# The order of gathers and accumulating additions in the last group of a mixture-of-experts layer

## The chip, the cores and the metric

The kernel runs on one core of one Trainium2 chip. The metric is the device time of one execution in microseconds, as the median of several runs; lower is better. Next to it stands one profiled execution, whose trace is read here.

## What is computed

A small vision and text model: 32 images are cut into 36 patches each, embedded, and joined to 128 text tokens, so each of 32 batches has 164 tokens of 192 numbers. Two attention blocks and one feed-forward block follow, and last a mixture-of-experts layer. This last one matters here. Cut to it:

```python
xg = x.reshape(G, S, D)                      # 8 groups of 656 tokens
probs = softmax(xg @ w_router)
gate, idx = top_k(probs, 2)
# each expert takes at most C = 205 tokens of a group, first choices first
expert_in  = einsum('gsec,gsd->egcd', dispatch, xg)
h          = relu(einsum('egcd,edf->egcf', expert_in, wi))
expert_out = einsum('egcf,efd->egcd', h, wo)
out        = einsum('gsec,egcd->gsd', combine, expert_out)
h = h + out
```

## The kernel before

All activations stay in on-chip memory (`h`, 82 rows by 64 tiles by 192). The first block of the program computes everything up to the router's logits, batch by batch. The second block is the expert layer, and is the one that the change touches. It works through 8 groups of 8 tiles (`G`, `GT` = 8), each group with 8 experts (`E`), each expert with 208 slots as two tiles of 104 rows.

The route of a group's data is as follows. POOL **scatters** the normalized rows of the group into a DRAM array `slots_in` by 16 indirect DMAs (L544), one group ahead. SyncE **loads** each expert's slots (L1372). TensorE turns them (`turn`, L1477), multiplies them up (`up`, L1487) and down (`down`, L1507), in the order turn of expert e+2, up of e+1, down of e. ScalarE copies each result out of the PSUM. For groups 0 to 6 it writes the result to a DRAM array `slots_out` (L1609). Afterwards POOL **gathers** from there, by 16 indirect DMAs (L1425), the rows that each token needs: 8 tiles for the first choice of expert (k = 0), 8 for the second (k = 1), in two halves of 4 tiles. VectorE **combines** them half by half (L1551, L1557) as soon as a half's eight gathers have landed, and SyncE **stores** the half (L1383). The gathers of group g-1 run while group g is computed.

The last group (7) goes another way, so that nothing is gathered after it. SyncE first stores the group's unchanged `h` rows to `out` (L1391) and loads `slot_meta`, the output row and the gate of each slot (L1393). ScalarE's `down` writes y scaled by the gate (L1602). POOL's `add_rows(e)` (L1432 to L1442) adds the expert's two tiles to `out` by two indirect DMAs with accumulation (L1438). I call these two a pair, and pair e that of expert e. What holds a pair back:

```python
pool.wait_ge(y_taken, E * (G - 1) + 2 * e + 2)
if e:
    pool.wait_ge(y_added[1 - e % 2], 32 * ((e + 1) // 2))
```

That is, ScalarE must have written expert e's y, and the pair of expert e-1 must have landed. The y tiles are two (`y[e % 2]`), so ScalarE writes expert e's only when the pair of expert e-2 has landed:

```python
wait(act, y_out[e % 2], 64 * g)
wait(act, y_added[e % 2], 32 * (e // 2))
```

POOL's order in the last group is written out by hand in `gather` (L1412 to L1430) and behind it: the 16 gathers of group 6 in four runs of four (half 0 k 0, half 0 k 1, half 1 k 0, half 1 k 1), pair 0, 1, 2 or 3 behind each run, and then pairs 4 to 7 (L1462). At the end POOL waits until all additions have landed (L1465), SyncE until all stores have (L1406), and ScalarE until the `slots_out` writes have (L1628).

Of the kernel before, what the change touches and what calls it, by code (L numbers as in the profile page):

```python
# [34 lines left out]
E, TOPK = 8, 2  # L35
G = 8
GT = NT // G
# [53 lines left out]
def program(nc, patchesT, txt, tok_w, tok_bias, tok_b, wq, wk, wv, wo, anchor_w, anchors, lam,  # L91
# [175 lines left out]


    full = {n: sem(f"{n}_in_psum") for n, _, _ in USES if n not in ("q0", "q1")}
    taken = {n: sem(f"{n}_taken") for n, _, _ in USES if n != "q1"}  # L270
    for late, early in (("k0", "q0"), ("k1", "q1")):
        full[early] = full[late]
# [61 lines left out]
    def wait(eng, s, value):  # L334
        if isinstance(value, int) and value <= 0:
            return
        eng.wait_ge(s, value)

    def wait_apart(eng, s, value):


        if not isinstance(value, int):
            value = eng.snap(value)
            eng.wait_ge(consts_in, CONSTS)
        wait(eng, s, value)
# [98 lines left out]
    def route_second(dve, g0, g1, before):  # L444

        V = nc.vector
        link, step = linker(dve, before + R_START)
        p, a, _, _, _ = route_views(g0, g1)
        c0, c1 = GCOLS * g0, GCOLS * g1
        link(V.scalar_tensor_tensor(out=p, in0=a, scalar=-2.0, in1=p, op0=ALU.mult, op1=ALU.add))  # L450
        route_best(link, 1, g0, g1)
        link(V.tensor_tensor_scan(r_scan[:, c0:c1], con[0:HT, C_RESET:C_RESET + c1 - c0], r_sel[:, c0:c1], 0.0,
                                  ALU.mult, ALU.add))
        link(V.tensor_tensor(r_before[:, c0:c1], r_scan[:, c0:c1], r_sel[:, c0:c1], ALU.subtract))
        assert step[0] == before + R_BEFORE, step[0]
# [60 lines left out]
    def group_rstd(pool, g):  # L516

        wait(pool, xg_var, g + 1)
        nc.gpsimd.tensor_tensor(g_rstd, g_var, con[0:HT, C_HALF:C_HALF + GT], ALU.pow).then_inc(xg_rstd, 1)  # L519

    def scatter_ready(pool, g):

        if isinstance(g, int) and g == 0:
            pool.wait_ge(routed, ROUTED_FIRST)
        else:
            wait(pool, xg_made, g + 1)
        wait(pool, scattered, 256 * g)
        src = to_slot[:, g, :] if isinstance(g, int) else to_slot[:, bass.ds(g, 1), :].rearrange("p a n -> p (a n)")
        nc.gpsimd.tensor_copy(to_slot_g[:, :], src).then_inc(to_copied, 1)

    def scatter(pool, g, first=0, last=TOPK * GT):

        if not isinstance(g, int):
            pool.wait_ge(consts_in, CONSTS)
        wait(pool, to_copied, g + 1)
        if isinstance(g, int) and g == 0:
            pool.wait_ge(xg_made, 1)
        for n in range(first, last):
            if isinstance(g, int) and g == G - 1 and n == GT:

                pool.wait_ge(scattered, 256 * g + 128)
                nc.gpsimd.tensor_copy(xg[:, :, D + 1], gate[:, g, 1, :]).then_inc(to_copied, 1)
                pool.wait_ge(to_copied, G + 1)
            nc.gpsimd.indirect_dma_start(  # L544
                out=slots_in, out_offset=bass.IndirectOffsetOnAxis(ap=to_slot_g[:, n:n + 1], axis=0),
                in_=xg[:, n % GT, :], in_offset=None, bounds_check=ALL_SLOTS - 1,
                oob_is_err=False).then_inc(scattered, 16)
# [806 lines left out]
    def group_loop(eng, body):  # L1354

        body(0, True, False)
        with eng.Fori(1, G - 2) as g:
            body(g, True, True)
        body(G - 2, True, True)
        body(G - 1, False, True)  # L1360

    with nc.Block() as blk:
# [45 lines left out]
        @blk.gpsimd  # L1408
        def _(pool):
            P = nc.gpsimd  # L1410

            def gather(g, between=()):  # L1412

                for n in range(2):
                    wait(pool, y_out[n], 64 * g + 64)

                wait(pool, combined, 2 * g)
                src = from_slot[:, g, :] if isinstance(g, int) else from_slot[:, bass.ds(g, 1), :].rearrange("p a n -> p (a n)")
                P.tensor_copy(from_slot_g[:, :], src).then_inc(from_copied, 1)
                wait_apart(pool, from_copied, g + 1)  # L1420
                for half in range(2):
                    for k in range(TOPK):
                        for t in range(HALF_GT * half, HALF_GT * (half + 1)):
                            n = k * GT + t
                            P.indirect_dma_start(  # L1425
                                out=yg[:, n, :], out_offset=None, in_=slots_out,
                                in_offset=bass.IndirectOffsetOnAxis(ap=from_slot_g[:, n:n + 1], axis=0),
                                bounds_check=ALL_SLOTS - 1, oob_is_err=False).then_inc(gathered[half], 16)
                        if between:
                            add_rows(between[2 * half + k])  # L1430

            def add_rows(e):  # L1432

# [3 lines that stand above are left out]
                for t in range(2):  # L1437
                    P.indirect_dma_start(  # L1438
                        out=out.rearrange("b t d -> (b t) d"),
                        out_offset=bass.IndirectOffsetOnAxis(ap=slot_rows[:, E * t + e:E * t + e + 1], axis=0),  # L1440
                        in_=y[e % 2][:, t, :], in_offset=None, bounds_check=B * T - 1, oob_is_err=False,
                        compute_op=ALU.add).then_inc(y_added[e % 2], 16)  # L1442

            pool.wait_ge(routed, ROUTED)

            group_rstd(pool, 1)

            def body(g, ahead, behind):
                if ahead:
                    scatter_ready(pool, g + 1)  # L1450
                    scatter(pool, g + 1)
                if ahead and not (isinstance(g, int) and g + 2 >= G):
                    group_rstd(pool, g + 2)
                if not ahead:
                    pool.wait_ge(kept_and_meta, 64)
                    P.tensor_copy(slot_rows[:, :].rearrange("p (t e) -> p t e", e=E), slot_meta[:, :, :, 0]).then_inc(to_copied, 1)
                    pool.wait_ge(to_copied, G + 2)
                if behind:
                    gather(g - 1, range(4) if not ahead else ())

            group_loop(pool, body)
            for e in range(4, E):  # L1462
                add_rows(e)
            for n in range(2):
                pool.wait_ge(y_added[n], 32 * (E // 2))  # L1465
# [258 lines left out]
```

## Time and profile before

| | |
|---|---|
| median of 3 runs | 1655.9 us (1653.82 to 1656.1) |
| profiled execution | 1645.35 us |
| its span, first to last instruction | 1643.6 us |
| TensorE busy | 1540.4 us, 94% of the span |
| ScalarE busy | 870.8 us, 53% |
| VectorE busy | 868.8 us, 53% |
| POOL busy | 775.2 us, 47% |
| gathers, L1425 | 112 DMAs, 1468 ns mean on POOL |
| scatters, L544 | 128 DMAs, 1414 ns mean on POOL |

How to read it: all times of the trace are microseconds from the start of the span. An engine's busy time says little about a stretch; the chain of work that ended last and the timelines of the engines say who waits for whom there. The duration of a DMA issued by POOL is the time that POOL spends on the instruction. When its data have landed is told apart, as the time from issue to landing. The group of 16 gathers and 8 pairs of additions treated here lies between 1568.9 us and the end of the span.

### The profile page before, as it was taken

What the parts mean: (1) busy time and instruction counts of PE and PEld (TensorE: products, weight loads), DVE (VectorE), ACT (ScalarE), POOL (GpSimd) and SP (SyncE); (2) the same over time, 40 slices, a digit from 0 to 9 for tenths busy, and PEclk for the clock granted to TensorE, in tenths of its full rate; (3) what the DMA queues carried; (4) which work ended last, traced back from release to release, by engine and by line L of the source; (5) the groups of instructions that cost most, each with busy time, mean ns of one, the idle gap of its engine ahead of it and who ended that gap; (6) DMA issues with size and microseconds to landing.
All of it is one profiled execution on the core that took longest, in us unless ns stands there. A gap on an engine that the chain in (4) does not pass through costs nothing. (4 is left out here: it accounts for less than half of the span.)

```text
span 1643.6 us, 39931 instructions
## 1 busy us (share of the span) xinstructions
PE 1540.4 (94%) x14640; PEld 1344.9 (82%) x14640; DVE 868.8 (53%) x2546; ACT 870.8 (53%) x3307; POOL 775.2 (47%) x692
## 2 busy tenths in 40 slices
PE   6799999999999999999999997769879999999994
PEld 6678888888888888888888886658879999999994
DVE  2477777777777777877877767543131120220100
ACT  1367677677677677776776773412222232333231
POOL 0234344343434434444343432606687777876365
PEclk9789999999999999999999997679989999999997
DMA  9994000000000000000000000264233333333322
GB/s 254 182 229 141 1 0 0 0 0 0 0 0 0 0 0 0 0 0 0 0 0 0 0 2 1 58 193 125 65 81 69 93 79 75 88 78 82 81 54 29
DMA packets 102296, 84.67 MB, mean 52 GB/s; under 512 B 33775, under 2 KB 96197, under 8 KB 102244
## 3 DMA queue, kind: packets, MB, share of 16 engines
q1 hardware_dynamic: 62668, 58.34, 14.3%
q0 software_dynamic: 33024, 16.67, 5.4%
q10 hardware_dynamic: 6552, 8.95, 1.7%
q8 instruction: 34, 0.56, 0.1%
q14 instruction: 18, 0.15, 0.0%
HBM read 39.92 MB, written 42.95 MB: 50 GB/s over the span
## 5 line engine op out<-in xcount | busy, mean ns | idle before, releaser
L1301 ACT ACTIVATE arena<-bank,arena 82x82 f32<-82x82 f32 (+1 forms) x768 | 263.7, 359 | 117.2 <-DVE arena L1083 117.2
L657 POOL TENSOR_TENSOR arena<-arena 82x492 f32<-82x492 f32 x180 | 178.4, 1004 | 241.2 <-DVE arena L1093 241.2
L1507 PE MATMUL bank<-arena 128*104 128x192 f32 x1536 | 265.2, 330 | 0.0
L1507 PEld LDWEIGHTS bank<-arena 128*104 128x104 f32 x1536 | 245.4, 170 | 15.8 <-issue 15.8
L1275 ACT ACTIVATE arena<-bank 82x492 f32<-82x492 f32 (+1 forms) x318 | 151.0, 525 | 178.3 <-PE bank L844 107.3
L1487 PE MATMUL bank<-arena 128*128 128x208 f32 (+1 forms) x1536 | 232.1, 351 | 0.0
L1487 PEld LDWEIGHTS bank<-arena 128*128 128x128 f32 (+1 forms) x1536 | 201.0, 191 | 16.3 <-issue 16.1
L644 POOL TENSOR_TENSOR arena<-arena,con 82x2 f32<-82x2 f32 x128 | 89.1, 696 | 255.2 <-DVE arena L1049 255.2
L544 POOL DMA_INDIRECT slots_in<-arena,to_slot_g x128 | 181.1, 1414 | 51.0 <-issue 50.0
L1425 POOL DMA_INDIRECT arena<-slots_out,from_slot_g x112 | 164.4, 1468 | 40.7 <-issue 38.9
L652 POOL TENSOR_TENSOR arena<-arena 82x492 f32<-82x492 f32 x64 | 92.6, 1463 | 156.3 <-DVE arena L1088 156.3
L1551 DVE SCALAR_TENSOR_TENSOR arena<-arena,h 82x192 f32<-82x192 f32 x56 | 19.8, 411 | 265.8 <-DMA arena<-slots_out,from_slot_g 265.8
L1301 ACT ACTIVATION_READ_ACCUMULATOR arena<-bank,arena 82x1 f32 x768 | 155.8, 203 | 0.0
L1588 ACT ACTIVATE arena<-bank 128x416 f32<-128x416 f32 (+1 forms) x256 | 89.5, 437 | 123.8 <-PE bank L1487 123.8
L729 PE MATMUL bank<-arena 128*96 128x164 f32 (+1 forms) x896 | 154.4, 314 | 0.0
L1291 ACT ACTIVATE arena<-bank,arena 82x164 f32<-82x164 f32 x384 | 144.6, 392 | 8.2 <-DVE arena L1070 8.2
L1083 DVE TENSOR_REDUCE arena<-bank 82x2 f32<-82x328 f32 (+1 forms) x288 | 125.0, 486 | 44.4 <-PE bank L809 41.2
L966 PE MATMUL bank<-arena 128*82 128x192 f32 x768 | 131.2, 328 | 3.3 <-ACT arena L1334 3.0
L729 PEld LDWEIGHTS bank<-arena 128*96 128x96 f32 (+1 forms) x896 | 131.6, 181 | 1.2 <-issue 0.5
L966 PEld LDWEIGHTS bank<-arena 128*82 128x82 f32 x768 | 114.1, 152 | 20.1 <-issue 9.2
L1606 ACT ACTIVATE arena<-bank 104x384 f32<-104x384 f32 x56 | 27.5, 490 | 171.7 <-PE bank L1507 171.7
L844 PE MATMUL bank<-con,arena 82*82 82x82 f32 x1152 | 106.9, 244 | 7.5 <-DVE arena L1109 7.2
(127 smaller groups left out, 2569.1 us busy)
## 6 DMA issues: line engine op xcount, KB each, us to landing
slots_in<-arena SPq DMA_DIRECT2D x1, 10088.0 KB, 62.6
arena<-slots_in SPq DMA_DIRECT2D x64, 157.6 KB
slots_out<-arena SPq DMA_DIRECT2D x1, 9984.0 KB, 88.7
slots_out<-arena ACTq DMA_DIRECT2D x56, 156.0 KB
arena<-in_wi SPq DMA_DIRECT2D x16, 384.0 KB, 6.1
arena<-in_wo_moe SPq DMA_DIRECT2D x8, 576.0 KB, 8.1
out<-arena SPq DMA_DIRECT2D x14, 240.0 KB
arena<-in_patchesT SPq DMA_DIRECT2D x2, 1296.0 KB, 10.5
```

Of the source, the lines that this page charges most:

```text
L544: nc.gpsimd.indirect_dma_start(out=slots_in, out_offset=bass.IndirectOffsetOnAxis(ap=to_slot_g[:, n:n + 1], axis=0), in_=xg[:, n % GT, :], ...
L657: op = P.tensor_tensor(rows, rows, inv, ALU.mult)
L729: mm(b[0:wide, m * T:(m + 1) * T], w[:, 1 - half, col + m * wide:col + (m + 1) * wide], xT[:, 1 - half, :], start=(m == 0), stop=False)
L844: op = tr(b[0:HT, j * HT:(j + 1) * HT], src, ident[0:HT, 0:HT])
L966: op = mm(b[0:HT, t * D:(t + 1) * D], hid[:, m, t * HT:(t + 1) * HT], ffn_out_s[:, m, :], start=(m == 0), stop=(m == FM - 1))
L1083: V.tensor_reduce(o, s, AX.X, ALU.max, negate=True).then_inc(nmax1_made[g], 1)
L1275: A(dst, src, ACT.Copy).then_inc(taken[name], 1)
L1291: op = A(p0[:, t, hd, :], bank[r][0:HT, m * T:(m + 1) * T], ACT.Exp, bias=nmax0[:, t, hd:hd + 1], accum_out=sum0[:, t, hd:hd + 1])
L1301: op = A(dst[:, hd, :], bank[r][0:HT, n * w:(n + 1) * w], ACT.Exp, bias=nmax1[:, t, hd:hd + 1], accum_out=sum1[:, t, hd:hd + 1])
L1425: P.indirect_dma_start(out=yg[:, n, :], out_offset=None, in_=slots_out, in_offset=bass.IndirectOffsetOnAxis(ap=from_slot_g[:, n:n + 1], ax ...
L1487: return mm(hid_banks[b][:, k * SLOTS:(k + 1) * SLOTS], wi_s[e][rows, c, m * 128:(m + 1) * 128], xinT[e % 2][rows, c, :], start=start, sto ...
L1507: op = mm(y_banks[e % 2][0:CT, t * D:(t + 1) * D], hidT[e % 2][:, m, t * CT:(t + 1) * CT], wo_moe_s[e][:, m, :], start=(m == 0), stop=(m = ...
```

## The change

In the last group a pair of additions stands behind the fourth gather, and behind each two gathers after that, but for the last two; pairs 6 and 7 follow the sixteenth gather. The loops over halves, choices and tiles are as before, and no other group is touched.

```diff
-            def gather(g, between=()):
+            def gather(g, between=False):
...
+                done = 0
                 for half in range(2):
                     for k in range(TOPK):
                         for t in range(HALF_GT * half, HALF_GT * (half + 1)):
                             n = k * GT + t
                             P.indirect_dma_start(
...
-                        if between:
-                            add_rows(between[2 * half + k])
+                            done += 1
+                            if between and done >= 4 and done % 2 == 0 and done < TOPK * GT:
+                                add_rows(done // 2 - 2)
...
                 if behind:
-                    gather(g - 1, range(4) if not ahead else ())
+                    gather(g - 1, not ahead)
 
             group_loop(pool, body)
-            for e in range(4, E):
+            for e in range(GT - 2, E):
                 add_rows(e)
```

The order on POOL in the last group, with g for a gather and A0 to A7 for the pairs:

```
before: gggg A0 gggg A1 gggg A2 gggg A3 A4 A5 A6 A7
after:  gggg A0 gg A1 gg A2 gg A3 gg A4 gg A5 gg A6 A7
```

## Rows read from the trace of the kernel before

**Rows 1.** Busy tenths of two engines in the span's 40 slices, from the page.

```profile
PE   6799999999999999999999997769879999999994
POOL 0234344343434434444343432606687777876365
```

**Rows 2.** POOL's timeline of the last group: start, us, instruction, [idle before].

```profile
1576.01 1.67 POOL L1438 DMA_INDIRECT out<-arena,slot_rows  x1 [0.30 <-issue]
1577.99 1.64 POOL L1438 DMA_INDIRECT out<-arena,slot_rows  x1 [0.30 <-issue]
1579.93 1.50 POOL L1425 DMA_INDIRECT arena<-slots_out,from_slot_g  x1 [0.30 <-issue]
1581.74 1.49 POOL L1425 DMA_INDIRECT arena<-slots_out,from_slot_g  x1 [0.30 <-DMA out<-arena,slot_rows]
1583.54 1.46 POOL L1425 DMA_INDIRECT arena<-slots_out,from_slot_g  x1 [0.30 <-issue]
...
1587.07 1.64 POOL L1438 DMA_INDIRECT out<-arena,slot_rows  x1 [0.31 <-issue]
...
1592.73 1.72 POOL L1425 DMA_INDIRECT arena<-slots_out,from_slot_g  x1 [0.31 <-DMA out<-arena,slot_rows]
...
1607.54 1.45 POOL L1425 DMA_INDIRECT arena<-slots_out,from_slot_g  x1 [0.31 <-issue]
1609.30 1.65 POOL L1438 DMA_INDIRECT out<-arena,slot_rows  x1 [0.30 <-issue]
...
1615.71 1.60 POOL L1438 DMA_INDIRECT out<-arena,slot_rows  x1 [2.84 <-ACT arena L1602]
...
1622.14 1.61 POOL L1438 DMA_INDIRECT out<-arena,slot_rows  x1 [2.91 <-ACT arena L1602]
...
1628.47 1.60 POOL L1438 DMA_INDIRECT out<-arena,slot_rows  x1 [2.81 <-ACT arena L1602]
...
1634.87 1.60 POOL L1438 DMA_INDIRECT out<-arena,slot_rows  x1 [2.88 <-DMA out<-arena,slot_rows]
1636.78 1.60 POOL L1438 DMA_INDIRECT out<-arena,slot_rows  x1 [0.30 <-issue]
```

**Rows 3.** The chain of work that ended last, in order of time: start, us, what.

```profile
1577.99 3.64 DMA out<-arena,slot_rows
...
1581.65 0.02 POOLq L1436
...
1589.01 3.63 DMA out<-arena,slot_rows
...
1600.24 3.59 DMA out<-arena,slot_rows
...
1630.38 3.59 DMA out<-arena,slot_rows
```

**Rows 4.** Line 1438, the additions: from issue to landing.

```profile
DMA to landing us min/median/max: 3.5/3.6/4.0
```

**Rows 5.** Line 1425, all 112 gathers: from issue to landing.

```profile
DMA to landing us min/median/max: 4.5/4.6/5.4
```

**Rows 6.** ScalarE's timeline: y of experts 2, 3, 4 and 5 written.

```profile
1587.49 0.73 ACT L1602 ACTIVATE arena<-bank,arena 104x192 f32<-104x192 f32 x2 [3.04 <-PE bank L1507]
...
1595.31 0.73 ACT L1602 ACTIVATE arena<-bank,arena 104x192 f32<-104x192 f32 x2 [3.04 <-PE bank L1507]
...
1604.00 0.73 ACT L1602 ACTIVATE arena<-bank,arena 104x192 f32<-104x192 f32 x2 [3.90 <-DMA out<-arena,slot_rows]
...
1614.97 0.73 ACT L1602 ACTIVATE arena<-bank,arena 104x192 f32<-104x192 f32 x2 [7.05 <-DMA out<-arena,slot_rows]
```

**Rows 7.** TensorE's timeline: its last matmuls, `down` of experts 6 and 7.

```profile
1614.22 8.05 PE L1507 MATMUL bank<-arena 128*104 128x192 f32 x48
```

**Rows 8.** The timeline, VectorE's last combining and the four stores of group 6.

```profile
1590.25 1.40 DVE L1551 SCALAR_TENSOR_TENSOR arena<-arena,h 82x192 f32<-82x192 f32 x4 [48.60 <-DMA arena<-slots_out,from_slot_g]
...
1593.12 22.81 SPq L1383 DMA_DIRECT2D out<-arena  x4
...
1613.82 1.40 DVE L1557 SCALAR_TENSOR_TENSOR arena<-arena 82x192 f32<-82x192 f32 x4
```

**Rows 9.** Line 1362, where the engines leave the last loop: duration ns, start.

```profile
L1362 SPq COMPARE_BRANCH  x1: 38/38/38, 1617.6 to 1617.6; - x1
...
L1362 POOLq DRAIN  x1: 2675/2675/2675, 1640.6 to 1640.6; - x1
```

## The prediction

> **What bounds the kernel now.** I started from the page's slices of the span. TensorE is at 90% or more in most slices; in the last one it is down to 4 tenths, and POOL, at 3 to 4 tenths in the first half of the program, is at 5 to 8 in most of the last slices [rows 1]. So the end of the kernel is not TensorE's. The next view is POOL's own timeline of the last group [rows 2]. The reader should see two regimes there. While gathers stand between the additions, POOL's gaps are 0.30 to 0.31 us, the normal pause between two of its instructions. From the fifth addition on (experts 4 to 7) each pair of accumulating DMAs is preceded by a gap of 2.81 to 2.91 us. The last row, at 1636.78, is the second DMA of expert 7, and the span ends 6.8 us after its start.
>
> The chain of waits says what fills these gaps: the additions are serial. Expert e's first DMA may issue only when expert e-1's second one has landed, 3.59 to 3.64 us after it began [rows 3]. POOL then starts again 0.90 us after the landing: 1630.38 + 3.59 = 1633.97, next start 1634.87 [rows 2, 3]. One uncovered step so costs 6.33 to 6.43 us (start of one expert's additions to the next: 1615.71, 1622.14, 1628.47, 1634.87), of which 3.2 us is POOL's work. A step with four gathers inside takes 11.06 us (1576.01 to 1587.07) and has no gap.
>
> The rest is early. TensorE ends at 1622.3 [rows 7]. ScalarE writes experts 0 to 3 as soon as TensorE delivers, but expert 4 at 1604.00 and expert 5 at 1614.97 [rows 6], both after additions of two experts before had landed: they wait for POOL's order, not the reverse.
>
> **The change part by part.** Instructions are neither added nor removed: 16 gathers and 16 accumulating DMAs, all on POOL. Only their order changes. Before: 4 gathers, then a pair after each four gathers (0 to 3), then four pairs bare (4 to 7). After: 4 gathers, pair 0, then two gathers ahead of each of pairs 1 to 5, two more gathers, pairs 6 and 7. Gaps before pairs 4, 5 and 6 can close; the one before pair 7 stays, since nothing is left to put there.
>
> POOL's costs [rows 2]: a pair 3.92 or 3.89 us with its pauses (1576.01 to 1579.93; 1.65 and 1.64 busy in general); two gathers 3.6 us (1.81 for the one behind an addition, 1.78 for the next: 1579.93, 1581.74, and 1583.54 for the third). I take 3.89 and 3.59, a period of 7.48 us.
>
> Do two gathers cover the landing? The second DMA of a pair begins 1.94 us before the first gather; the next pair's turn comes 1.94 + 3.59 = 5.53 us after that start. Landing plus restart is 3.63 + 0.90 = 4.53 us. Slack: 1.0 us. That POOL's queue takes the landing while gathers handed over before are still running is seen in the chain: the queue's wait at L1436 for pair 0 ends at 1581.65 [rows 3], while POOL goes on through its gathers without a gap of more than 0.31 us [rows 2]. The shortest landing seen is 3.5 us, and the longest seen of an addition is 4.0 [rows 4], which still fits.
>
> Is the expert's row ready? ScalarE's write needs TensorE and the landing of pair e-2. The pace of TensorE is 7.82 us an expert (1587.49 to 1595.31 at ScalarE [rows 6]); it is 0.34 us slower than POOL's new period, so the margin shrinks with each expert. Placing the pairs from 1576.01: pair 1 at 1583.5, 2 at 1591.0, 3 at 1598.5, 4 at 1606.0, 5 at 1613.4. Expert 5 comes from TensorE at 1595.31 + 2 x 7.82 = 1610.95, is written in 0.73 and could start 0.90 later, at 1612.6: 0.9 us early. Expert 6: the 48 matmuls from 1614.22 are those of experts 6 and 7 [rows 7], half of 8.05 us ends at 1618.3, so the pair could start at 1619.9. Pair 6's turn on POOL is 1613.44 + 3.89 + 3.59 = 1620.9. Expert 7 is at ScalarE by 1622.3, written by 1623.1. Pair e-2 has always landed some 10 us before. So POOL's own instructions set the pace, TensorE has 0.9 to 1.0 us in reserve.
>
> The tail: pair 6's second DMA begins at 1620.92 + 1.91 = 1622.83, lands at 1626.43, pair 7 begins at 1627.3 and its second DMA at 1629.2. Before that was 1636.78: **7.5 us earlier**. Cross-check by gaps: three gaps of 2.84, 2.91 and 2.81 shrink to 0.30 each, 7.7 us, less some 0.1 where a gather behind an addition costs 0.05 more. Bounds: the gather at 1592.73 took 1.72 instead of 1.46 [rows 2], right where a landing let the queue go on; if each of six steps paid those 0.26, the gain is 6.0 us. If the first of the two gathers costs nothing extra, 7.7 us.
>
> **What is queued behind.** The gathers of the second half now end later: the last begins at 1613.44 + 3.89 + 1.81 = 1619.1 instead of 1607.54. VectorE's combining waits for all eight. From the start of the last gather to the end of VectorE's work was 1615.22 - 1607.54 = 7.7 us [rows 2, 8], SyncE's two stores then issued by 1615.93 and its wait for their landing ended by 1617.6 [rows 8, 9]: 10.1 us in all. After: 1619.1 + 10.1 = 1629.2, against the landing of pair 7 at 1629.2 + 3.6 = 1632.9. It is hidden by 3.7 us. The first half's combining moves from 1590.25 to about 1594; its store has nothing behind it but the second half's. Cost: nothing. POOL's closing drain of 2.7 us [rows 9] stays.
>
> **Rivals.**
> *A. Forecast*: POOL keeps busy, 7.5 us gained. 0.82 (gains of 5.5 to 8.5 us).
> *B. Cover partly short.* If an addition with gathers close behind and ahead lands like a gather's worst case, 5.4 us [rows 5], each of six steps (to pairs 1 to 6) is 5.4 + 0.90 - 5.53 = 0.8 us late: 4.6 us lost, 2.9 gained, time 1653.0. For it: gathers and additions share POOL's one DMA queue. Against: additions 0, 1 and 2, with gathers on both sides, landed in 3.64, 3.63 and 3.59, the bare one in 3.59 [rows 3]. 0.09.
> *C. TensorE paces it later.* In the timed runs, 10.6 us longer than the profiled one, TensorE may be a little slower here. It has 0.9 us of slack at expert 6, and each further us costs one until expert 7's pair. Two us slower would leave 6.4 us gained, 1649.5; it is inside the range and counted with A.
> *D. Slower: order in the shared queue.* An addition's transfers queue behind two gathers just issued, and the next pair waits for them. It decides from a landing of 5.53 - 0.90 + 7.55/6 = 5.9 us: from there the six steps lose more than 7.55 us. At 6.6 us, six steps lose 6 x 1.97 = 11.8 us, 4.3 us slower: 1660.2. The row that speaks for it is the gathers' landing of 4.5 to 5.4 [rows 5]; against it the three additions behind four gathers, 3.59 to 3.64. 0.04. By the Trainium skill, "DMA: Bandwidth & Descriptors", section "SWDGE vs HWDGE vs iDMA", all DMAs issued from GpSimd share one context whose rings are drained in order, which is the footing of this rival; by that rule an addition behind a backlog would be late, and the trace shows no backlog behind four gathers.
> *E. The store ends it.* It has 3.7 us; only beyond that it costs. To be no gain it would have to take 11 us more than now. 0.01.
> *F. No change in effect*: the order is fixed at build time and the waits are constants, so the pairs do move; that something unseen (in the 10.6 us that the profiled run lacks) eats the gain within 0.2%: 0.04.
>
> **How the numbers follow.** The profiled execution took 1645.35 us for a span of 1643.6; its own forecast is 1637.8 (span 1636.1). The median of the runs is 1655.9, 10.6 above; nothing in the trace says where those lie, and I carry the difference over unchanged: 1655.9 - 7.5 = 1648.4. Range: case A's gains of 5.5 to 8.5 us, widened on either side by the 2.1 to 2.4 us that the runs shown spread: 1645.0 to 1652.5. B at 1653.0, D, and the most of F lie outside, some 0.17 with A's own tails. About 0.2%, 3.3 us, is what a measurement of this kernel can tell from no change. Faster by more: A and a third of B, 0.85. Within: the rest of B, E, and 0.03 of F, 0.10. Slower: D and 0.01 of F, 0.05.
>
> **What would show it.** In POOL's timeline each pair followed by exactly two gathers, pairs 7.5 us apart, gaps of 0.3 us everywhere but before pair 7 (2.8 us). ScalarE's writes of experts 4 and 5 at TensorE's pace, 7.8 us apart. VectorE's last combining some 11.6 us later, and still SyncE's end before pair 7's landing. Landings of additions of 3.5 to 4.0 us. Wrong would be: gaps before pairs 1 to 6 (B or D; the length of the landing says which), ScalarE released by TensorE just before each pair (C), or SyncE's last wait ending after POOL's (E).

## The result, and the profile after

The changed kernel took 1645.26 us, the median of 4 executions (1643.54 to 1646.05), against 1656.0 us for the kernel before (4 executions, 1653.82 to 1657.78). The ratio is 0.9932, with a 95% interval of 0.9917 to 0.9948. By the ratio that is 11.3 us less, with 8.6 to 13.7 us possible (the two medians differ by 10.7): faster, as forecast, but by more than the 7.5 us that were forecast, and 0.9932 of 1655.9 us is 1644.6, 0.4 us below the stated range.

The profiled execution took 1645.41 us with a span of 1643.6 us. This is to a tenth the span of the profiled execution before. Whoever compares the two spans alone reads "no change". The last group has to be read by itself. POOL's timeline of it, after the change (start, us, instruction, [idle before]):

```profile
1576.45 1.48 POOL L1426 DMA_INDIRECT arena<-slots_out,from_slot_g  x1 [0.95 <-POOL from_slot_g L1419]
...
1583.53 1.67 POOL L1440 DMA_INDIRECT out<-arena,slot_rows  x1 [0.31 <-issue]
1585.51 1.64 POOL L1440 DMA_INDIRECT out<-arena,slot_rows  x1 [0.30 <-issue]
1587.45 1.50 POOL L1426 DMA_INDIRECT arena<-slots_out,from_slot_g  x1 [0.30 <-issue]
1589.26 1.49 POOL L1426 DMA_INDIRECT arena<-slots_out,from_slot_g  x1 [0.30 <-DMA out<-arena,slot_rows]
1591.06 1.65 POOL L1440 DMA_INDIRECT out<-arena,slot_rows  x1 [0.30 <-issue]
...
1598.54 1.65 POOL L1440 DMA_INDIRECT out<-arena,slot_rows  x1 [0.30 <-issue]
...
1604.23 1.70 POOL L1426 DMA_INDIRECT arena<-slots_out,from_slot_g  x1 [0.30 <-DMA out<-arena,slot_rows]
1606.23 1.65 POOL L1440 DMA_INDIRECT out<-arena,slot_rows  x1 [0.30 <-issue]
...
1613.70 1.65 POOL L1440 DMA_INDIRECT out<-arena,slot_rows  x1 [0.30 <-issue]
...
1621.17 1.65 POOL L1440 DMA_INDIRECT out<-arena,slot_rows  x1 [0.30 <-issue]
...
1628.64 1.65 POOL L1440 DMA_INDIRECT out<-arena,slot_rows  x1 [0.30 <-issue]
...
1635.07 1.60 POOL L1440 DMA_INDIRECT out<-arena,slot_rows  x1 [2.85 <-DMA out<-arena,slot_rows]
1636.97 1.60 POOL L1440 DMA_INDIRECT out<-arena,slot_rows  x1 [0.30 <-issue]
```

The reader is to see the gaps in the brackets: three of the four long ones [rows 2] are gone, and the one before pair 7 stays. From the first pair to pair 7's second DMA it is 1636.97 - 1583.53 = 53.4 us, against 1636.78 - 1576.01 = 60.8 before: 7.3 us gained. The pairs begin 7.47 to 7.53 us apart but for one step of 7.69, in which a gather took 1.70 us (1604.23).

The same 7.3 us are lost again ahead of it: pair 0 begins at 1583.53 instead of 1576.01 in this execution. Nothing was changed there. The stages ahead of the last group (stretch, its length, TensorE busy, granted clock, DMA share, GB/s), in the profile after:

```profile
0.00:130.00 130.00, 106.02 (x861) 0.86 1.02 220
130.00:1000.00 870.00, 864.64 (x9931) 1.00 0.02 5
1000.00:1300.00 300.00, 248.38 (x1679) 0.84 0.33 87
1300.00:1560.00 260.00, 259.05 (x1718) 1.00 0.35 83
```

and in that of before:

```profile
0.00:130.00 130.00, 104.77 (x882) 0.88 1.03 230
130.00:1000.00 870.00, 864.35 (x9926) 1.00 0.01 4
1000.00:1300.00 300.00, 250.52 (x1716) 0.86 0.34 90
1300.00:1560.00 260.00, 258.50 (x1715) 1.00 0.34 81
```

TensorE got through 882 matmuls in the first 130 us before and 861 after, and through 1716 and 1679 in the stretch from 1000 to 1300 us, where the program goes over from batches to experts and TensorE often idles; the mean granted clock there is 0.84 instead of 0.86 of full speed. Between and behind, at 1.00, the two do not drift apart (9926 and 9931, 1715 and 1718 matmuls). Together that is 50 matmuls fewer in the profile after; at the 0.15 us that one takes at full clock on average (258.50 us for 1715) it comes to 7.5 us, an estimate, and pair 0 is 7.5 us late. So the profile of before was a lucky execution: 1645.35 us, where the timed ones took 1655.9.

The other engines stand as the prediction placed them. ScalarE writes the experts' rows at TensorE's pace, 7.83 us from expert 4 to 5 and 7.44 to 6, released by TensorE throughout:

```profile
1610.54 0.73 ACT L1604 ACTIVATE arena<-bank,arena 104x192 f32<-104x192 f32 x2 [3.04 <-PE bank L1509]
...
1618.37 0.73 ACT L1604 ACTIVATE arena<-bank,arena 104x192 f32<-104x192 f32 x2 [3.04 <-PE bank L1509]
...
1625.81 0.73 ACT L1604 ACTIVATE arena<-bank,arena 104x192 f32<-104x192 f32 x2 [3.04 <-PE bank L1509]
```

These are experts 4, 5 and 6. Before, the rows of experts 4 and 5 were released by landings of additions [rows 6]. Expert 6's is written at 1626.54 and could start 0.90 us later, at 1627.4; pair 6 starts at 1628.64, so TensorE has 1.2 us in reserve in this profile. VectorE and SyncE at the end:

```profile
1631.84 1.40 DVE L1553 SCALAR_TENSOR_TENSOR arena<-arena,h 82x192 f32<-82x192 f32 x4 [27.26 <-DMA arena<-slots_out,from_slot_g]
1633.27 1.40 DVE L1559 SCALAR_TENSOR_TENSOR arena<-arena 82x192 f32<-82x192 f32 x4
```

and where the engines leave the loop (duration ns, start):

```profile
L1362 SPq COMPARE_BRANCH  x1: 38/38/38, 1637.1 to 1637.1; - x1
...
L1362 POOLq COMPARE_BRANCH  x1: 41/41/41, 1640.5 to 1640.5; - x1
L1362 POOLq DRAIN  x1: 2675/2675/2675, 1640.7 to 1640.7; - x1
```

SyncE's stores have landed at 1637.1, POOL's last addition by 1640.5: the stores are still hidden, by 3.4 us. The additions' landings, last, are as before but for the longest, 4.6 us where 4.0 had been seen:

```profile
DMA to landing us min/median/max: 3.5/3.6/4.6
```

### The profile page after: what moved, and what is told of

Its sections match the earlier page's. It is cut to its first block and busy times, and to the rows that moved or that the text cites. A ratio compares the mean times of both kernels' runs of the same rounds, so it can differ in the third digit from the quotient of the medians.

```text
span 1643.6 us, 39931 instructions
## 1 busy us (share of the span) xinstructions
PE 1547.8 (94%) x14640; PEld 1351.9 (82%) x14640; DVE 868.6 (53%) x2546; ACT 870.9 (53%) x3307; POOL 775.3 (47%) x692
## 3 DMA queue, kind: packets, MB, share of 16 engines
q10 hardware_dynamic: 6552, 8.95, 1.7%
## 5 line engine op out<-in xcount | busy, mean ns | idle before, releaser
L1489 PE MATMUL bank<-arena 128*128 128x208 f32 (+1 forms) x1536 | 235.7, 354 | 0.0
```

The costliest lines, as they stand in the source:

```text
L1489: return mm(hid_banks[b][:, k * SLOTS:(k + 1) * SLOTS], wi_s[e][rows, c, m * 128:(m + 1) * 128], xinT[e % 2][rows, c, :], start=start, sto ...
```

## The experiments

Theory T: the change closes three gaps in POOL's last group and gains 7.3 us; what the first comparison showed beyond that is the spread of the executions ahead of that group. The rivals are named in the expectations. The measure used beside the time is the **stretch**, from the start of the last group's first gather to the start of pair 7's second DMA. It was 67.8 us in the profile before (1568.94 to 1636.78) and 60.5 after.

**The unchanged kernel against itself.** No edit.

> The unchanged kernel against itself: how much of the measured 10.7 us is spread. Theory T (the change gains the 7.3 us that the last group's traces differ by, the rest is where an execution's first 1550 us happened to fall): ratio 1.000 within 0.0015, single executions spread over 5 us or more, and in this profile POOL's last group, from the first pair to pair 7's second DMA, is 60.8 us whatever the whole time. Rival R (the timed executions of the kernel before have a longer last group than its profile showed, so the change gains 10 to 11 us there): in a profile with a span of 1650 us or more that stretch is 63 us or more.

The ratio was 1.0000 (0.9983 to 1.0016). Its 12 executions lay between 1647.21 and 1656.08 us; the 33 executions of the same kernel taken beside them lay between 1644.74 and 1658.08, median 1653.62, and one of the 33 alone was shorter than the 1645.35 us of the first profile. The profiled one had a span of 1649.1 us, 5.5 more than that of the first profile, and a stretch of 1642.38 - 1574.99 = 67.4 us; from the first pair on it is 60.3 us, 0.5 less than expected. The span stays just short of the 1650 us that rival R names. But the last group took no part in these 5.5 us, and executions of one program differ by up to 13 us, more than the whole gain.

**The changed kernel again.** No edit. It ran on the chip of the run above.

> The changed kernel again, on another chip. Theory T: 7.0 to 8.0 us less than the kernel before in the same rounds, ratio 0.9952 to 0.9958, interval within 0.993 to 0.998; the stretch from the first pair to pair 7's second DMA is 53.4 us. Rival R: 10 to 11 us less again, ratio 0.993 to 0.9942.

The ratio was 0.9953 (0.9936 to 0.9970), 7.8 us; the stretch was 1635.55 - 1575.18 = 60.4 us, 53.3 from the first pair on. Theory T's numbers, and not those of R, though R's 0.9942 lies within the interval.

**All pairs behind all gathers.** Seven uncovered gaps instead of four:

```diff
-                    gather(g - 1, not ahead)
+                    gather(g - 1)
...
-            for e in range(GT - 2, E):
+            for e in range(E):
```

> All 16 gathers first, then the eight pairs bare: seven uncovered gaps instead of four. Theory T (each uncovered gap costs 2.55 us, 2.85 less the normal 0.30): first gather to pair 7's second DMA 75.1 to 75.5 us against 67.8 before, time 7.3 us above the kernel before (ratio 1.0044); TensorE, held back by y tiles not yet free, still ends well before POOL. Rival R2 (what counts is POOL's total work, gaps are filled by nothing else): no change against before.

The ratio was 1.0046 (1.0028 to 1.0065), 7.6 us slower. POOL's timeline of its pairs (the first of each):

```profile
1609.38 1.67 POOL L1440 DMA_INDIRECT out<-arena,slot_rows  x1 [0.30 <-issue]
...
1615.85 1.60 POOL L1440 DMA_INDIRECT out<-arena,slot_rows  x1 [2.86 <-ACT arena L1604]
...
1622.20 1.60 POOL L1440 DMA_INDIRECT out<-arena,slot_rows  x1 [2.85 <-ACT arena L1604]
...
1634.80 1.60 POOL L1440 DMA_INDIRECT out<-arena,slot_rows  x1 [2.82 <-DMA out<-arena,slot_rows]
```

Seven gaps of 2.77 to 2.86 us (three are shown), steps of 6.3 to 6.5 us, stretch 1655.76 - 1581.16 = 74.6 us; 75.1 to 75.5 was expected; the seven steps are 6.35 us on average, where 0.07 to 0.13 more had been allowed for each. POOL's total work is the same as in the other orders, so the rival by which only that counts falls. The releasers differ between "ACT" (ScalarE) and "DMA" (a landing), yet the gap does not: the row of a later expert, which this pair does not wait for, is written 0.9 us after the same landing, just when POOL restarts. The name in the bracket is of the last event, not of the cause.

The ten executions lay in two bunches, four at 1655.2 to 1657.7 us and six at 1662.3 to 1664.2; the profile is of the upper one. What parts them stays open, so the 7.6 us support the slope less firmly than the stretch does.

**One gather between the pairs.** Ten gathers first:

```diff
-                            if between and done >= 4 and done % 2 == 0 and done < TOPK * GT:
-                                add_rows(done // 2 - 2)
+                            if between and done >= 10 and done < TOPK * GT:
+                                add_rows(done - 10)
```

> Ten gathers, then pairs 0 to 5 with one gather between any two, pairs 6 and 7 at the end (GGGGGGGGGG A0 G A1 G A2 G A3 G A4 G A5 G A6 A7). One gather of 1.8 us fills a gap of 2.55 only in part: a step of 1.94 + 3.63 + 0.90 = 6.47 us from one pair's start to the next, idle of about 1.1 us before each of pairs 1 to 6 (0.8 over the normal pause) and 2.85 before pair 7. Theory T: first gather to pair 7's second DMA 64.8 us against 67.8 before and 60.5 after: 3.0 us below the kernel before. Rival D (gathers close ahead delay the landing): with only one gather close by, landings shorter than with two, and less than 2 us worse than the changed kernel.

Its timeline around pairs 1 and 2, and the landings of all additions (line 1440):

```profile
1599.84 1.50 POOL L1426 DMA_INDIRECT arena<-slots_out,from_slot_g  x1 [0.30 <-issue]
1603.09 1.61 POOL L1440 DMA_INDIRECT out<-arena,slot_rows  x1 [1.74 <-ACT arena L1604]
...
1606.91 1.50 POOL L1426 DMA_INDIRECT arena<-slots_out,from_slot_g  x1 [0.30 <-issue]
1609.45 1.62 POOL L1440 DMA_INDIRECT out<-arena,slot_rows  x1 [1.04 <-ACT arena L1604]
```

```profile
DMA to landing us min/median/max: 3.5/3.5/4.4
```

A gap of 1.04 us in place of 2.85: one gather fills 1.8 us, as expected. Pair 0's two DMAs took 1.86 and 1.75 instead of 1.65, and the second landed after 4.4 us instead of 3.6, the longest of all: that makes the gap before pair 1 1.74 us and the stretch some 0.8 longer. It was 1643.36 - 1577.97 = 65.4 us (64.8 expected), 2.0 to 2.5 less than before. The time could not show it: ratio 0.9993 (0.9975 to 1.0012), where 0.9982 was expected. The median landing was 3.5 us, against 3.6 with two gathers close by, and the changed kernel is 4.9 us shorter in the stretch, not less than 2: two gathers close by do not slow landings as a rule. What made this one late stays open; in the order before this one, pair 0's second DMA stood behind sixteen gathers and landed after 3.6 us.

**The unchanged and the changed kernel a third time, on another chip.** No edit.

> The unchanged kernel once more, as the yardstick of the call. Theory T (all spread lies ahead of the last group): the stretch from the first gather of the last group to pair 7's second DMA is 67.3 to 67.9 us; the start of that first gather lies anywhere from 1569 to 1582 us and falls the later, the lower the mean granted clock is (0.960 gave 1568.9, 0.951 gave 1581.2). Rival R: a stretch of 69 us or more where the whole is long.

> The changed kernel a third time. The two comparisons so far gave ratios of 0.9932 and 0.9953, together 9.6 us, against 7.0 to 7.3 in the traces' last groups. Theory T: ratio 0.9948 to 0.9965 (the first comparison was the outlier), stretch 60.3 to 60.6 us. Rival R (something of 2 us or more is gained ahead of the last group as well): ratio below 0.9945 again, and the last group's first gather starts earlier than in the unchanged kernel's profiles at the same clock.

The unchanged kernel: ratio 1.0004 (0.9992 to 1.0017), span 1653.5 us at a mean granted clock of 0.954, first gather at 1579.30, stretch 1646.66 - 1579.30 = 67.4 us:

```profile
1579.30 1.48 POOL L1425 DMA_INDIRECT arena<-slots_out,from_slot_g  x1 [0.95 <-POOL from_slot_g L1419]
...
1646.66 1.60 POOL L1438 DMA_INDIRECT out<-arena,slot_rows  x1 [0.30 <-issue]
```

A span 9.9 us longer than in the first profile, with a stretch 0.5 us shorter: rival R falls. The changed kernel: ratio 0.9962 (0.9948 to 0.9976), stretch 1635.70 - 1575.41 = 60.3 us.

Together the three comparisons, weighted by their intervals, give 0.9950 with 0.0009 either side: 8.3 us, 6.8 to 9.8. The 7.0 to 7.3 us of the stretches lie within. The first and the third interval only touch, at 0.9948, so the three agree less well than their intervals alone would have it. The starts of the first gather were 1568.9, 1575.0 and 1579.3 in the unchanged kernel's profiles (mean granted clock 0.960, 0.958, 0.954), 1576.5, 1575.2 and 1575.4 in the changed one's (0.955, 0.957, 0.960). The lowest clocks go with the latest starts, but 0.960 stands beside both 1568.9 and 1575.4. Nothing shows a gain ahead of the last group. Three profiles each, with starts up to 10 us apart, cannot exclude one of a few us; the times leave room for up to 2.8 (9.8 less 7.0).

**One gather ahead of each of pairs 6 and 7.**

```diff
-                            if between and done >= 4 and done % 2 == 0 and done < TOPK * GT:
-                                add_rows(done // 2 - 2)
+                            if between and done in (4, 6, 8, 10, 12, 14, 15):
+                                add_rows(min(done // 2 - 2, 5) + done // 15)
...
-            for e in range(GT - 2, E):
+            for e in range(GT - 1, E):
```

> The changed order but for the end: one gather ahead of pair 6 and one ahead of pair 7 (GGGG A0 GG A1 GG A2 GG A3 GG A4 GG A5 G A6 G A7). Each of the two last steps is then bound by landing and restart, 1.94 + 3.63 + 0.90 = 6.47 us, instead of 7.48 + 6.41: the stretch is 60.4 - 0.95 = 59.5 us, 0.9 us less than the changed kernel, if the stores of the second half stay hidden: last gather at 54.9 us from the first one, SyncE's end 10.1 later at 65.0, POOL's last landing at 63.1 and its drain to 65.9. Rival E (the stores end the kernel): SyncE's last wait ends after POOL's landing by 2 us and the span gains nothing. By time alone not to be told from the changed kernel: ratio against before 0.9947 to 0.996.

The stretch was 1630.19 - 1570.74 = 59.45 us (59.5 expected), with gaps of 1.17 before pair 6 and 1.14 before pair 7:

```profile
1621.80 1.62 POOL L1440 DMA_INDIRECT out<-arena,slot_rows  x1 [1.17 <-ACT arena L1604]
...
1628.27 1.61 POOL L1440 DMA_INDIRECT out<-arena,slot_rows  x1 [1.14 <-DMA out<-arena,slot_rows]
```

Where the engines leave the loop:

```profile
L1362 POOLq COMPARE_BRANCH  x1: 41/41/41, 1633.9 to 1633.9; - x1
L1362 POOLq DRAIN  x1: 2675/2675/2675, 1634.1 to 1634.1; - x1
L1362 SPq COMPARE_BRANCH  x1: 38/38/38, 1635.8 to 1635.8; - x1
```

SyncE's wait does end 1.9 us after POOL's, but POOL's drain runs to 1636.8 and is the end all the same. The stores so had 2.7 us more in reserve than the prediction gave them. By time this order stood at 0.9948 (0.9935 to 0.9961), against 0.9962 for the changed kernel beside it. By its stretch it is 0.8 to 1.1 us better than the changed kernel, and level with the next order; the times are in line with that but cannot prove it.

**Three gathers in front.**

```diff
-                            if between and done >= 4 and done % 2 == 0 and done < TOPK * GT:
-                                add_rows(done // 2 - 2)
+                            if between and done in (3, 5, 7, 9, 11, 13, 15):
+                                add_rows((done - 3) // 2)
...
-            for e in range(GT - 2, E):
+            for e in range(GT - 1, E):
```

> Three gathers in front instead of four, then two ahead of each of pairs 1 to 6 and one ahead of pair 7 (GGG A0 GG A1 GG A2 ... GG A6 G A7). Tests the reserve of TensorE of 0.9 us: POOL would be 1.8 us earlier with every pair, more than the reserve. Theory T with TensorE at 7.82 us an expert: the pairs start on POOL's own pace up to pair 2 and then wait for ScalarE's rows, gaps of 0.5 to 0.8 us before pairs 3 to 5 put down to ScalarE, pair 5 at 43.6 us from the first gather and pair 6 at 51.1, against 44.7 and 52.2 in the changed kernel; stretch 59.5 us. Rival (TensorE has more in reserve than the rows say): pair 6 at 50.3 us and gaps of 0.3 us throughout.

Its POOL timeline at the first DMAs of pairs 2, 3, 4, 5 and 6:

```profile
1591.82 1.65 POOL L1440 DMA_INDIRECT out<-arena,slot_rows  x1 [0.57 <-issue]
...
1599.30 1.65 POOL L1440 DMA_INDIRECT out<-arena,slot_rows  x1 [0.30 <-issue]
...
1607.09 1.64 POOL L1440 DMA_INDIRECT out<-arena,slot_rows  x1 [0.43 <-issue]
...
1614.91 1.65 POOL L1440 DMA_INDIRECT out<-arena,slot_rows  x1 [0.67 <-issue]
...
1622.40 1.64 POOL L1440 DMA_INDIRECT out<-arena,slot_rows  x1 [0.31 <-issue]
```

Pair 5 is 43.7 us behind the first gather and pair 6 51.2, as expected of a TensorE that holds them (43.6 and 51.1), where POOL's own pace gives 42.7 and 50.3. The gaps are 0.57 before pair 2, 0.30 before 3, 0.43 and 0.67 before 4 and 5; not 0.5 to 0.8 before 3 to 5, and the trace calls them "issue", not ScalarE. For pairs 4 and 5 ScalarE's timeline says more:

```profile
1605.45 0.73 ACT L1604 ACTIVATE arena<-bank,arena 104x192 f32<-104x192 f32 x2 [3.04 <-PE bank L1509]
...
1613.28 0.73 ACT L1604 ACTIVATE arena<-bank,arena 104x192 f32<-104x192 f32 x2 [3.04 <-PE bank L1509]
```

The rows of experts 4 and 5 were written at 1606.18 and 1614.01, and the pairs began 0.91 and 0.90 us later. The gap before pair 2 is not TensorE's: expert 2's row would have allowed 1591.4. It is a landing. The 4.8 us of line 1440's landings are those of the second DMA of pair 1, issued at 1586.01, the longest of an addition in the ten profiles:

```profile
DMA to landing us min/median/max: 3.5/3.6/4.8
```

1586.01 + 4.8 + 0.9 is 1591.7, and pair 2 began at 1591.82: here the cover of two gathers fell short, by 0.3 us. The stretch was 1630.75 - 1571.24 = 59.5 us, the ratio 0.9951 (0.9936 to 0.9966).

## Why the prediction was right, and where it was wrong

**Which gaps close: right.** The three before pairs 4 to 6 went to 0.30 us, the one before pair 7 stayed at 2.85, and the second DMA of pair 7 comes 7.3 us earlier against pair 0, where 7.5 had been summed. The 0.2 us are the one gather of 1.70 us. The bound of 0.26 us in each of six steps, read from one gather of 1.72 us behind a landing, did not come: of the six gathers behind a landing five took 1.48 or 1.49 us. The slope holds in both directions: three gaps less gave 7.0 to 7.3 us in the stretch, three gaps more 6.8 to 7.2.

**The cover: right as a rule, with less to spare than said.** The landings in the chain, of second DMAs with gathers on both sides, took 3.46 to 3.60 us, and no pair from 1 to 6 waited in the three profiles of the changed kernel. But the 3.5 to 4.0 us that were forecast for all landings did not hold. The longest landing of an addition was 3.9 to 4.1 us in the three profiles of the unchanged kernel, 4.3 to 4.6 in those of the changed one, 4.4 to 4.8 in the three other orders with gathers between, and 3.6 with all gathers in front. The cover holds a second DMA's landing of 5.53 - 0.90 = 4.63 us; a first DMA, issued 1.95 us earlier, has that much more. In the changed kernel the long ones were first DMAs and cost nothing; with one gather between, and with three in front, one was a second DMA and cost 0.8 and 0.3 us. So rival B's mechanism does occur, in one or two of 16 additions and not in each step, and B and D as priced both fall. By the section of the Trainium skill named in rival D, "DMA: Bandwidth & Descriptors", section "SWDGE vs HWDGE vs iDMA", GpSimd's DMAs go through one context and its rings are drained packet by packet. An order of this kind would have held nothing up here: by the medians, a gather lands 4.6 us after its issue, and an addition issued 1.8 us behind it only at 1.8 + 3.6 = 5.4; so no run here shows the rule at work. What makes single landings late stays open.

**TensorE's reserve: right, and small.** 0.9 to 1.0 us was predicted; before pair 6 it was 1.2, 0.8 and 0.9 us in the three profiles of the changed kernel. Moving everything 1.8 us forward ran into it.

**The stores: hidden, for one more reason than given.** The prediction compared SyncE's end with POOL's last landing. The bound is POOL's drain behind it, 2.7 us later.

**What failed: the step that carried the 10.6 us between the profiled execution and the median over unchanged, and with it the width of the range.** The sum was made against one execution, and the base it was laid on was a median of three that lay high: later groups of executions of the same kernel had medians of 1653.6 (33), 1652.2 (12), 1651.8 (12) and 1650.2 us (18). A slower chip is not the reason, as it would have held back the changed kernel too, whose medians were 1645.3, 1645.3 and 1643.6. The range allowed for a spread of 2.1 to 2.4 us, said to be that of the three runs shown (it is 2.1 to 2.3); 33 executions spread by 13 us. The first comparison, 11.3 us with an interval reaching down to 8.6, is the one of the three that does not include 7.3; by the three together, 0.9950 of 1655.9 us is 1647.6, inside the range. That it came out so large is the luck of which executions were drawn, as far as these runs tell. The mechanism and its size were right; the base was not. The rows did hold the warning: a profiled execution 10.6 us below the median, of a kernel whose runs were taken to agree within 2.4 us.

## What to carry to other kernels

Where one engine issues a chain of transfers that must wait for each other, count what it can issue in between against landing plus restart, here 3.6 + 0.9 us (two gathers, 3.6 us, are enough because the second DMA of the pair covers 1.9 of it itself, and they leave 1.0 us for a late landing): independent work beyond that is wasted in one gap and missing in the next, so spread it, and leave the unavoidable gap only where nothing is left. Then check who has been hidden behind the old gaps: here the supplier had 0.8 to 1.2 us in reserve and the last stores 3.4 us and a drain.

Before adding a gain to a median, compare the profiled execution with the timed ones. If they differ by more than the gain, the base is not known that well; state the gain as a difference, and measure it by a stretch of the trace that the change bounds.

## What the runs showed that was not expected

All of the spread arose ahead of the last group. The first gather of that group began between 1568.9 and 1581.2 us in ten profiles of kernels that are the same up to there, while two stretches of one kernel differed by 0.5 us at most. In the slowest, with all pairs at the end, TensorE got through 819 matmuls in the first 130 us (882 in the first profile) at a mean granted clock of 0.83 there, and 1683 between 1000 and 1300 us at 0.84. What decides it from one execution to the next stays open.

In that kernel TensorE also stood idle for 8.95 us in the last group, waiting for a tile. Before the pause it had 1.00 of its clock, that is 2.4 GHz; in the pause and the 6.5 us behind it, 0.73 and 0.58 on average, a mixture of the two levels:

```profile
1600.00:1607.00 7.00, 7.00 (x47) 1.00 0.40 96
1608.00:1616.00 8.00, 0.00 (x0) 0.73 0.27 38
1616.40:1622.90 6.50, 6.50 (x29) 0.58 0.32 56
1622.90:1627.00 4.10, 4.10 (x28) 1.00 0.30 31
```

An `up` that takes 3.55 us at full clock took 5.84 there. It cost nothing, since POOL was the bound. The first 130 us and those from 1000 to 1300, where executions drift apart, are stretches in which TensorE pauses too and its mean granted clock is below 1.00; that the pauses are the cause is not shown.

Single DMAs of POOL in the middle of the last group took 1.56 to 1.86 us instead of 1.50 to 1.65, in seven of the ten profiles, once or twice each. Their cause stays open; they cost 0.1 to 0.3 us each.
